# ScalarE's loop over expert pairs: the register load moved from before a column copy to after it

## The edit

ScalarE's turn no longer begins with the copy of the next pair's columns. `tile_columns` moves behind `gate` and `output` of the same pair, and goes two pairs ahead instead of one. Two pairs are copied before the first turn. The loads of registers move with it: four values before the first turn (two before), eight in each turn, four in the last (six before).

```diff
 def pairs(q0, lap, n=RA, first=False, more=True):

-    column = columns_of(q0 * 2 + 2, 2 * n if more else 2 * n - 2)
+    column = columns_of(q0 * 2 + 4, 2 * n if more else 2 * n - 4)
     for i in range(n):
-        if i < n - 1 or more:
-            tile_columns(q0 + i + 1, i + 1, column[2 * i:2 * i + 2])
         gate(q0 + i, i)
         if i > 1 or not first:
             output(q0 + i - 2, (i - 2) % RA, lap - (i < 2))
+        if i < n - 2 or more:
+            tile_columns(q0 + i + 2, i + 2, column[2 * i:2 * i + 2])

 act.wait_ge(s_known, 1)
-tile_columns(0, 0, columns_of(0, 2))
+column = columns_of(0, 4)
+for q in range(2):
+    tile_columns(q, q, column[2 * q:2 * q + 2])
 pairs(0, 0, first=True)
```

## What the kernel has to compute

```python
x = x + 0.5 * ffn(layernorm(x))
x = x + attention(layernorm(x))      # 16 heads, chunks of 128 tokens
x = x + 0.5 * ffn(layernorm(x))      # the same weights as the first

# ffn: a mixture of 32 experts, 6 of them for each token
scores = softmax(x @ gate.T)         # 32 scores, 3 of 8 groups kept, then the best 6
for each expert e:                   # w1, w3: 128 x 256, w2: 256 x 128
    h = silu(x @ w1[e].T) * (x @ w3[e].T)
    y += share[:, e] * (h @ w2[e].T)
y += (silu(x @ sw1.T) * (x @ sw3.T)) @ sw2.T    # one shared expert
```

## Where the time went without the edit

| | |
|---|---|
| median of 3 timed runs | 889.05 us (886.68 to 889.87) |
| profiled execution | 884.66 us |
| its span | 882.8 us |
| TensorE, matmuls busy | 741.2 us (84%) |
| TensorE, weight loads busy | 591.6 us (67%) |
| VectorE busy | 513.6 us (58%) |
| GpSimd busy | 464.7 us (53%) |
| ScalarE busy | 358.1 us (41%) |
| all L501 column copies | 256, 91.5 us busy, 407 ns each |
| all L478 Silus | 128, 48.8 us busy, 381 ns each |

### Profiler output for the unedited kernel

One profiled execution on the slowest core, in us unless ns is written; L12 is line 12 of the kernel. 1 busy time (PEld: TensorE's weight loads), 2 busy tenths in 40 slices (PEclk: granted clock), 3 DMA queues, 4 the chain that ended last, 5 costly groups with the idle time before them and its releaser, 6 DMA issues. The chain is left out here.

```text
span 882.8 us, 16130 instructions
## 1 busy us (share of the span) xinstructions
PE 741.2 (84%) x4554; PEld 591.6 (67%) x4555; DVE 513.6 (58%) x1439; ACT 358.1 (41%) x799; POOL 464.7 (53%) x487
## 2 busy tenths in 40 slices
PE   6797999999998987999999484699999999898800
PEld 5566788888877645777777383578888887774500
DVE  6676954434322557899996469795444442246632
ACT  3261444445445314557766223444444444430000
POOL 4004755555245455788863320475555525577784
PEclk9977999999999999899999755599999999999955
DMA  6882466544345552222231140144444434583334
GB/s 213 312 373 60 148 241 240 200 169 152 108 148 174 208 196 85 81 73 79 85 126 39 36 179 12 55 141 152 149 149 166 153 110 146 160 288 85 100 96 148
DMA packets 43590, 128.79 MB, mean 146 GB/s; under 512 B 8432, under 2 KB 16784, under 8 KB 40720
## 3 DMA queue, kind: packets, MB, share of 16 engines
q1 hardware_dynamic: 25104, 77.76, 23.4%
q0 software_dynamic: 18432, 50.36, 19.6%
HBM read 78.80 MB, written 49.28 MB: 145 GB/s over the span
## 5 line engine op out<-in xcount | busy, mean ns | idle before, releaser
L405 POOL DMA_INDIRECT back<-token_table,slots x192 | 186.7, 973 | 217.3 <-DVE slots L653 96.6
L923 PE MATMUL bank<-w,xt 128*128 x1024 | 246.9, 384 | 17.2 <-ACT xt L501 16.4
L923 PEld LDWEIGHTS bank<-w,xt 128*128 128x128 f32 x1024 | 187.4, 191 | 47.6 <-issue 25.7
L699 DVE TENSOR_TENSOR mids<-mids,bank 128x256 f32<-128x256 f32 x128 | 53.8, 420 | 210.2 <-ACT mids L478 210.2
L501 ACT COPY xt<-ring 128x256 f32 x256 | 91.5, 407 | 116.2 <-issue 63.6
L943 PE MATMUL bank<-w,mids 128*128 x512 | 132.3, 382 | 0.1
L429 POOL DMA_INDIRECT back<-slot_table,combine x76 | 77.2, 1016 | 73.2 <-PE bank L923 55.6
L943 PEld LDWEIGHTS bank<-w,mids 128*128 128x128 f32 x512 | 87.4, 190 | 8.4 <-issue 1.4
L689 DVE COPY ring<-bank 128x512 f32 (+1 forms) x96 | 66.1, 689 | 31.2 <-PE bank L913 30.4
L201 POOL DMA_INDIRECT ring<-slot_table,combine x64 | 65.1, 1018 | 27.1 <-issue 17.4
L478 ACT ACTIVATE mids<-bank 128x256 f32<-128x256 f32 x128 | 48.8, 381 | 71.8 <-PE bank L923 71.6
(11 more groups left out here) (208 smaller groups left out, 1100.2 us busy)
## 6 DMA issues: line engine op xcount, KB each, us to landing
slot_table<-gT SPq DMA_DIRECT2D x32, 512.0 KB, 2.8
slot_table<-ey SPq DMA_DIRECT2D x32, 512.0 KB, 2.8
w<-in_w SPq DMA_DIRECT2D x12, 1024.0 KB, 17.1
slot_table<-w SPq DMA_DIRECT2D x6, 1024.0 KB
token_table<-back SPq DMA_DIRECT2D x8, 512.0 KB, 2.9
back<-token_table,slots POOLq DMA_INDIRECT x192, 2.8
x<-in_x SPq DMA_DIRECT2D x4, 512.0 KB, 5.5
turn_a<-in_turn SPq DMA_DIRECT2D x4, 512.0 KB, 3.5
```

Source lines behind the costliest of these rows:

```text
L405: pool.indirect_dma_start(out=rows[q % RX][:, a * H:(a + 1) * H], out_offset=None, in_=table, in_offset=bass.IndirectOffsetOnAxis(ap=slots ...
L699: nc.vector.tensor_tensor(two(eg[u % 2][:, :]), two(es[u % 2][:, :]), part(u, 1), ALU.mult).then_inc(e_g, 1)
L923: last = nc.tensor.matmul(bH[u % 2][:, a * 2 * I:(a + 1) * 2 * I], xt[u % 2][:, a * H + k * P:a * H + (k + 1) * P], w13[:, bass.ds(expert[ ...
```

## A guess before measuring

TensorE was taken to bound the stage of pairs, losing time to ScalarE's register loads. Removing 22.5 us, less 2.4 and 0.8 given back, makes 19.3, so 889.05 falls to 869.8 us, range 863.5 to 879.6.

## On the chip

Change in run time: -2.6%.

The kernel after takes 865.1 us (median of 10 runs, 861.65 to 869.37). The kernel before, timed beside it, takes 888.88 us (10 runs). The ratio is 0.9741, with a 95% interval of 0.972 to 0.9763: 23.8 us are gone. The forecast was 869.8 us in a range of 863.5 to 879.6. The profiled execution of after took 868.3 us, its span 866.5.

What follows compares the result with a forecast made beforehand.

Steps and rivals of the forecast that it cites:

- What bounds the kernel: In the stage of pairs TensorE is the bound, busy 115.38 of 119.00 us; only its remaining waits can be won.
- the 22.5 us: TensorE's removable loss to looped loads: 18 x 0.68 in pairs with `transpose_in`, 3 x 1.58 and 3 x 1.85 in those without.
- The cost of the load in its new place: Load between column copy and `gate`, taken at 2.51 to 2.78 us: hidden with `transpose_in`, TensorE waits 0.3 to 0.5 without.
- looped loads that change by over 0.6 us: One of the signs named beforehand that would show the prediction wrong, on ScalarE's register loads in the loop.
- 2.4 us given back in stage B: Last pairs, without `transpose_in`: late products make TensorE wait about 0.3 and 0.5 us, three loads in each layer.
- 0.8 us in the first turns: First loop turn: `gate(4)` queues behind the load, so VectorE loses 0.4 us in each layer; bounds 0 and 1.8.
- The order of work: ScalarE's list stays the same; only the load and loop's end move, from before `up(q0+1)`'s copy to behind it, before `gate(q0)`.
- stage A hidden: Pairs 0 to 44, with `transpose_in`: the moved load is covered by `up(q0+1)`, 0.65 us to spare, cost 0.
- Edits at nothing: Four registers ahead of the first turn, its load after copy(1), fewer values last, DMA and queue order: priced at no cost.
- the carrying over to the median: The profiled execution, 4.4 us under the timed median, would fall to 865.4; the same difference was applied to 889.05.
- the first of them: Rival: ScalarE's load is shorter without an `output` just ahead, 1.76 us, giving 867.4 us; chance 0.18.
- The slower rival: Load stretched beside column copies, `gate` holds TensorE; slower from 1.3 us stretch, doubled costs 34 us, so 923; chance 0.03.

Runs made afterwards that it cites:

- the doubled one: The new order with column starts two places further in the table, each register load done twice, even values used from one, odd from the other: 919.77 us, one run.
- new order two behind: The kernel after with column starts two places further in the table, so looped loads begin two behind a multiple of four: 870.71 us, ratio to before 0.9797.

## Review

### Why the prediction was right, and where it was not

- **What bounds the kernel, and the 22.5 us.** Right. Both stages now run at TensorE's own spacing, and the two layers gave 10.3 and 11.8 us, 22.1 in all.
- **The cost of the load in its new place.** This is the step that failed: "I take the looped figures, since the loop stays." The looped load took 0.55 us in the steady turns, not 2.51, and below the lower end of the bounds too (1.76). By the prediction's own sign, looped loads that change by over 0.6 us, this step is wrong. So the two terms that rest on it, 2.4 us given back in stage B and 0.8 us in the first turns, are both 0 in after. With those at 0 the forecast would have been 889.05 - 22.5 = 866.6, against 865.1 measured. That 869.8 still came near is luck as far as the load goes: in its new place even a load of 2.51 us was priced at no more than 2.4 + 0.8 = 3.2 us.
- **Why it failed.** The working followed when the load is issued, and not from where it reads. The diff holds `q0 * 2 + 2` turned into `q0 * 2 + 4`, and it was read as a matter of which pair comes next. The trace of before had the sign: TensorE's loop loads eight values from a multiple of eight, at L902 (the kernel before).

```profile
L902 PEldq TENSOR_LOAD <-which x52: 331/590/2052, 85.8 to 783.6; - x52
```

  The median is 0.59 us for the same table and mostly the same number of values, beside 2.51 at L490. Two loads of one size at a ratio of four ask for a reason.
- **The order of work.** Right as a mechanism, seen where the load is long: stage A hidden, `transpose_mid` late in stage B, VectorE late in the first turns. The terms were too small in stage B (0.3 to 0.6 and 0.8 for 0.3 and 0.5), as they held the lateness and not the 0.3 us behind it, and a little too large in the second layer's first turns (0.2 for 0.4). Its total came out near: 870.71 for 869.8. But in after this order carries none of the gain that the place had not already brought.
- **Edits at nothing, and the end.** Right. Counted from the first `up` of its layer, no copy or store of the stage came over 0.1 us later, and no gather over 0.4; the second layer's part arrived at the end, and the carrying over to the median holds: the first profile of before was the one with the short end.
- **The rivals.** A short load was the first of them, at 1.76 us and 867.4, for another reason (no `output` just ahead). By the prediction's own working a load of 1.76 would also have cost nothing in the first turns (`multiply(4)` at 104.47 - 0.75 = 103.72, ahead of 104.04), so this rival's sum should have been 866.6. The load does not wait for copies, and the change does what it says. The slower rival was priced from a load of 2.51 + 1.3 = 3.8 us on; at 4.4 the doubled one was slower than before by some 32 us, nearly the 34 that the prediction had for 5.0.
- **The Trainium skill's figure.** The Trainium skill (Runtime: NRT & Kernel Launch, section Instruction fetch mechanics) has some 200 ns for each register, said there with a view to the loads that the runtime puts in. The loads that don't begin on a multiple of four agree when ScalarE is idle: 1.76 / 8 = 0.22. Those that do begin there don't: 0.55 / 8 = 0.07. The measurement decides.

### What to carry to other kernels

Where a register load stands on the path, look first at where its block begins: moving that to a multiple of four values, with a value or two unused if need be, took the load from 2.5 us to 0.78 here, in one line, and brought as much as the whole change. Then place the load, and the loop's end with it, behind work already handed over, so that what is left of it is hidden. And where a change moves an instruction, read what else its edit changes, the index above all, and compare the instruction with its like on other engines before taking its old duration along.

### What the runs showed of the hardware

- A register load on ScalarE whose block begins on a multiple of four takes 0.32 us for one group of four values and 0.23 for each further group; one that begins elsewhere takes 0.22 to 0.25 us for each single value (for eight values 0.55 and 1.76 us, for four 0.32 and 0.92). These are the figures of an idle ScalarE.
- For eight values the long form takes 2.1 to 2.9 us in the working loop and 1.75 in an idle ScalarE; in the last turn, behind the loop, it keeps the idle price (1.34 us for six; one of the doubled loads of four there took 2.13). The short form is 0.55 in both, but for the first two turns of each layer in the new order (0.87 to 1.31). What adds the time is open.
- After a wait of TensorE for a product the next `up` comes 0.3 us later than the wait alone explains, in both kernels where this was seen (new order two behind, and the doubled load).
- TensorE's loads, which all begin on a multiple of four, have exceptions too: the longest of L902 above is 2.05 us. The cause is open.
- GpSimd's gathers behind the last pairs take 0.96 us each, and two to five of them 3 us or more; in two executions of the kernel before it was two and four (100.0 and 105.1 us from the last `up` to the end).
